# First layer of a two-layer attention block: TensorE's order within a window row regrouped, ScalarE's copies ordered to match

## Chip, cores, metric

One core of one Trainium2 chip. The metric is the device time of one launch in microseconds (us).

## Reference

The input is 32 images of 56 x 56 x 192 floats. Two layers are applied, each to a group-normalized input and each with a residual. The second ("outlook attention") is untouched by the change. The first is shifted-window attention with 7 x 7 windows and 6 heads of 32 channels:

```python
x = x + _L0_conv_ref(_gn(x), qkv_weight, qkv_bias, proj_weight, proj_bias, rel_bias_table)
# inside _L0_conv_ref, per window of N = 49 tokens:
qkv = xw @ qkv_weight.T + qkv_bias
q = q * head_dim ** (-0.5)
attn = jnp.einsum('whnd,whmd->whnm', q, k) + rel_bias[None] + mask
attn = jax.nn.softmax(attn, axis=-1)
out = jnp.einsum('whnm,whmd->whnd', attn, v)
out = out @ proj_weight.T + proj_bias
```

## The kernel before

The kernel runs the first layer over all images (function `window_layer`), then the second (`outlook_layer`). The first works in **window rows**: 8 rows per image, 256 in all, each 8 windows (392 tokens) wide, held as 4 pairs of windows, numbered p = 0 to 3, in two halves (pairs 0, 1 and pairs 2, 3). Rows are software-pipelined: one step finishes row r ("attend": from probabilities to output) and starts row r + 1 ("front": from normalized input to probabilities). Each engine has its own program, whose order is written out by hand in `pe_step`, `dve_step`, `act_step` and a loop for GpSimd; each works through its list strictly in order, and the lists meet at semaphores (`wait_ge`; `past` and `at` are wrappers of it).

What the stages are, with the lines of the profile:

- `pe_qk` (L240): queries and keys of row r + 1, 3 blocks n = 0, 1, 2 in the two banks QK[0] and QK[1]. Block n = 0 waits until `dve_residual` (L420) of the row before has read the projection out of QK[0] (`res_done[0]`), block 1 the same for QK[1], block 2 for ScalarE's `act_q` (L251).
- `pe_v` (L274): values of row r + 1, in halves 0 and 1, into the bank VB. ScalarE's `act_v` (L298) copies half 1, VectorE's `dve_v` (L292) half 0; half 1 waits for the copy of half 0.
- `pe_turn` (L367): transposes of the probabilities of pair p into one of two banks PT; ScalarE's `act_turned` (L392) copies them into one of two buffers `pt`.
- `pe_logits` (L311): logits of one half of row r + 1. VectorE then does `dve_bias` (L320) and `dve_centre` (L333 maximum, L336 subtraction) on that half.
- `pe_attend` (L385): probabilities by values for pair p, into the one bank OB. After two pairs ScalarE's `act_outputs` (L398, L399) copies that half of OB into `o`.
- `pe_proj` (L410, L412): the projection. It waits for both halves of `o` (`o_ready`) and writes QK[0], then QK[1].
- VectorE's order in a step is: keys L264, values L292, bias and centring of half 0, bias and centring of half 1, in some rows statistics of the next image (L98), residual L420 twice, sum L350 of the new probabilities and reciprocal L353, measurements L430.
- ScalarE's order in a step is: L251, L254, L257, the copies of turned probabilities and outputs, the normalization L227 of a later row, values L298, exponential L343 (which waits for the centring of both halves). GpSimd then scales the probabilities (L358), for which the next step's first transpose waits.

Of an image's 8 steps j = 0 to 7, steps 2 to 5 have the statistics L98 (two rows each) on VectorE before the residual. Step 6 has two small matmuls (L109, L127) and a square root on ScalarE with a table load (L137), followed by a short VectorE computation (L144, L146) for which L227 waits. The last image has none of these.

The matmuls are of two shapes: L240, L274, L367, L410 and L412 load a stationary tile of 96 or 128 columns, L311 and L385 one of 64 columns, which is placed in one half of the columns of the array.

The part of `pe_step` that is reordered stood like this (with `front` and `attend` true, the usual case):

```python
pe_turn 0, pe_turn 1 | pe_logits half 0 | pe_attend 0 | pe_turn 2 | pe_attend 1 | pe_turn 3
| pe_logits half 1 | pe_attend 2, pe_attend 3 | pe_v half 1 | pe_proj
```

Of the kernel before, what the change touches and what calls it, by code (L numbers as in the profile page):

```python
# [53 lines left out]
def at(eng, sem, value):  # L54

    if isinstance(value, int) and value <= 0:
        return
    eng.wait_ge(sem, value)
# [7 lines left out]
def past(eng, sem, value):  # L66


    at(eng, sem, value + 1)
# [83 lines left out]
def window_layer(nc, x_in, x1, mv1, w_qkv, w_proj, b_proj, rel, mask, gmat_d, kmask_d, ident_d):  # L153
    with ExitStack() as ctx:
# [75 lines left out]
        def pe_qk(pe, r, s):  # L230

            pe.wait_ge(xn_ready, 2 * (r + 1))
            for n in range(3):
                if n < 2:
                    past(pe, res_done[n], r - 1)
                else:
                    pe.wait_ge(q_ready, r + 1)
                for kc in range(NC):
                    rows = CH + kc
                    mm = pe.matmul(QK[n % 2][:, 0:ROW], wqkv[0:rows, kc, n * 128:(n + 1) * 128],  # L240
                                   xn[0:rows, s, kc, :, 0:NTOK], start=(kc == 0), stop=(kc == NC - 1))
                mm.then_inc(qk_raw, 1)
# [4 lines left out]
        def act_q(act, r, s):  # L247

            past(act, s_raw, 2 * (r - 1))
            act.wait_ge(qk_raw, 3 * r + 1)  # L250
            act.activation(q[:, s, :, 0:NTOK], windows(QK[0][:, 0:ROW]), ACT.Copy, scale=QSCALE) \  # L251
                .then_inc(q_ready, 1)
            act.wait_ge(qk_raw, 3 * r + 3)
            act.activation(q_rest[0:64, s, :, 0:NTOK], windows(QK[0][0:64, 0:ROW]), ACT.Copy, scale=QSCALE) \  # L254
                .then_inc(rest_ready, 1)
            for h in range(RH):
                act.activation(kbd_rest[HD * h:HD * (h + 1), s, h, :],  # L257
                               QK[0][64 + HD * h:64 + HD * (h + 1), 0:ROW], ACT.Copy).then_inc(rest_ready, 1)
# [9 lines left out]
        def pe_v(pe, r, s, half):  # L268

            at(pe, v_ready[1 - half], 4 * (r + half))  # L270
            for p in range(2):
                for kc in range(NC):
                    rows = CH + kc
                    mm = pe.matmul(VB[:, p * C:(p + 1) * C],  # L274
                                   xn[0:rows, s, kc, 4 * half + 2 * p:4 * half + 2 * p + 2, :]
                                   .rearrange("p w n -> p (w n)"),
                                   wqkv[0:rows, kc, 2 * C:3 * C], start=(kc == 0), stop=(kc == NC - 1))
            mm.then_inc(v_raw, 1)
# [21 lines left out]
        def pe_logits(pe, r, s, half):  # L300

            pe.wait_ge(k_ready, r + 1)
            pe.wait_ge(rest_ready, (1 + RH) * (r + 1))
            at(pe, s_biased, 2 * r + half)
            for p in range(2):
                for stationary, moving, cols in ((q, kbd, slice(0, QH * NTOK)),
                                                 (q_rest, kbd_rest, slice(QH * NTOK, HEADS * NTOK))):
                    for w in range(2):
                        win = 4 * half + 2 * p + w
                        rows, keys = slice(64 * w, 64 * w + 64), slice(win * NTOK, (win + 1) * NTOK)  # L310
                        mm = pe.matmul(SB[p][rows, cols], stationary[:, s, win, :], moving[:, s, :, keys],  # L311
                                       start=True, stop=True)
            mm.then_inc(s_raw, 1)
# [47 lines left out]
        def pe_turn(pe, r, s, p):  # L361

            if p == 0:
                pe.wait_ge(prob_ready, r + 1)
            past(pe, pt_ready, 4 * r + max(p - 1, 0))
            for hp in range(3):
                mm = pe.transpose(PT[p % 2][:, hp * 128:(hp + 1) * 128],  # L367
                                  prob[:, s, p, 2 * hp:2 * hp + 2, :].rearrange("p h m -> p (h m)"),
                                  ident[:, :])
            mm.then_inc(pt_raw, 1)  # L370

        def pe_attend(pe, r, s, p):

            past(pe, pt_ready, 4 * r + p + 1)
            if p == 0:
                for half in range(2):
                    pe.wait_ge(v_ready[half], 4 * (r + 1))
            if p % 2 == 0:
                past(pe, o_ready, 2 * r + p // 2)
            for w in range(2):  # L380
                col = (2 * (p % 2) + w) * NTOK
                for hp in range(3):
                    rows = 64 * (hp % 2)
                    cols = col + (hp // 2) * (ROW // 2)
                    mm = pe.matmul(OB[rows:rows + 64, cols:cols + NTOK], vbd[:, s, 2 * p + w, hp, :],  # L385
                                   pt[:, p % 2, hp, 64 * w:64 * w + NTOK], start=True, stop=True)
            mm.then_inc(pv_done, 1)

        def act_turned(act, r, p):
            past(act, pt_raw, 4 * r + p + 1)  # L390
            past(act, pv_done, 4 * r + max(p - 1, 0))
            act.activation(pt[:, p % 2, :, :].rearrange("p h n -> p (h n)"), PT[p % 2][:, 0:384],  # L392
                           ACT.Copy).then_inc(pt_ready, 1)

        def act_outputs(act, r, s, half):
            past(act, pv_done, 4 * r + 2 * half + 2)
            lo, hi = half * (ROW // 2), (half + 1) * (ROW // 2)
            act.activation(o[:, s, 0, lo:hi], OB[:, 0:ROW // 2], ACT.Copy)  # L398
            act.activation(o[0:64, s, 1, lo:hi], OB[0:64, ROW // 2:ROW], ACT.Copy).then_inc(o_ready, 1)  # L399

        def pe_proj(pe, r, s, k_after):
            past(pe, o_ready, 2 * (r + 1))
            for c in range(NC):
                if k_after and c == 0:
                    pe.wait_ge(rest_ready, (1 + RH) * (r + 2))
                elif k_after:
                    pe.wait_ge(k_ready, r + 2)
                else:
                    past(pe, res_done[c], r)
                pe.matmul(QK[c][0:CH, 0:ROW], wp_sb[:, 0, c * CH:(c + 1) * CH], o[:, s, 0, :],  # L410
                          start=True, stop=False)
                pe.matmul(QK[c][0:CH, 0:ROW], wp_sb[:, 1, c * CH:(c + 1) * CH], o[:, s, 1, :],  # L412
                          start=False, stop=True).then_inc(proj_raw, 1)
# [36 lines left out]
        def pe_step(pe, r, s, attend=True, front=True, statistics=None):  # L450
            if front:
                pe_qk(pe, r + 1, 1 - s)
            if statistics is not None:
                stats.mean_mm(pe, statistics)
            if front:
                pe_v(pe, r + 1, 1 - s, 0)
            if attend:
                pe_turn(pe, r, s, 0)
                pe_turn(pe, r, s, 1)
            if front:  # L460
                pe_logits(pe, r + 1, 1 - s, 0)
            if attend:
                if statistics is not None:
                    stats.var_mm(pe, statistics)
                    pe.wait_ge(stats.step, statistics * STAT_STEPS + 23)
                pe_attend(pe, r, s, 0)
                pe_turn(pe, r, s, 2)
                pe_attend(pe, r, s, 1)
                pe_turn(pe, r, s, 3)
            if front:  # L470
                pe_logits(pe, r + 1, 1 - s, 1)
            if attend:
                pe_attend(pe, r, s, 2)
                pe_attend(pe, r, s, 3)
            if front:
                pe_v(pe, r + 1, 1 - s, 1)
            if attend:
                pe_proj(pe, r, s, front)

        def dve_step(dve, r, s, attend=True, front=True, last_row=0, statistics=None, measure=None):  # L480
# [22 lines left out]
        def act_step(act, r, s, attend=True, front=True, image=None, statistics=None):  # L503

            if front:
                act_q(act, r + 1, 1 - s)
            if attend:
                act_turned(act, r, 0)
                act_turned(act, r, 1)
                act_turned(act, r, 2)  # L510
                act_outputs(act, r, s, 0)
                act_turned(act, r, 3)
            if statistics is not None:
                stats.root(act, statistics)
            if attend:
                act_outputs(act, r, s, 1)
            if image is not None:
                act_norm(act, r + 2, image, s)
            if front:
                act_v(act, r + 1, 1 - s)  # L520
                act_exp(act, r + 1, 1 - s)
# [815 lines left out]
```

## Time and profile before

| | |
|---|---|
| median of 3 runs | 7950.88 us (7947.93 to 7953.17) |
| the profiled execution | 7947.97 us, span on the core 7946.2 us |
| granted TensorE clock, mean | 0.995 |
| busy: PE, PEld, DVE, ACT, POOL | 7674.3, 5867.1, 5891.0, 4120.0, 1553.4 us |

PE is TensorE's matmul side and PEld its weight loads, DVE is VectorE, ACT is ScalarE, POOL is GpSimd, SP is SyncE. The first layer takes the first half of the span, roughly 3970 us; VectorE has its 338 residual operations of L420 in the window from 1000 to 3700 us, two per window row, so 169 rows. Each fp32 matmul of the program appears as two matmul records (the transposes as one).

### The profile page before, as it was taken

Reading aid. Unit: us, or ns where it says so; the run is one execution under the profiler, and the core shown is the slowest. Engines: PE = TensorE matmul, PEld = TensorE weight load, DVE = VectorE, ACT = ScalarE, POOL = GpSimd, SP = SyncE. Lnnn points to the kernel's source line nnn. Section 1 sums busy time; section 2 is a strip of 40 time slices with the busy share of each in tenths; the row PEclk is TensorE's granted clock in tenths of the full one; section 3 lists DMA queues with packets and bytes.
Section 4 is the critical chain, followed back from the end, with each engine's and each line's share of the span. In section 5 each row is a group of like instructions: output and inputs, shape, how many; then the busy total and the mean of one; then the engine's idle time right before and its main releaser. Section 6 shows DMA issues by size and latency. Waiting matters only on the chain. (4 is left out here: it accounts for less than half of the span.)

```text
span 7946.2 us, 193906 instructions
## 1 busy us (share of the span) xinstructions
PE 7674.3 (97%) x74372; PEld 5867.1 (74%) x74372; DVE 5891.0 (74%) x8561; ACT 4120.0 (52%) x8995; POOL 1553.4 (20%) x1298
## 2 busy tenths in 40 slices
PE   7999999999999999999988999999999999999999
PEld 5777777777777777777766787787788778778777
DVE  6878787888878787888866667667767676766675
ACT  4555555555555555555544454445445445545543
POOL 1111111111111111111112222222222222222222
PEclk9999999999999999999998999999999999999999
DMA  1110101011111101011111122112212212221221
GB/s 41 38 48 24 48 24 48 24 48 33 40 46 26 48 24 48 24 48 31 42 36 55 49 70 75 57 56 75 67 47 73 75 53 60 75 66 48 75 70 48
DMA packets 95559, 394.69 MB, mean 50 GB/s; under 512 B 14066, under 2 KB 14962, under 8 KB 88883
## 3 DMA queue, kind: packets, MB, share of 16 engines
q1 hardware_dynamic: 95026, 387.29, 17.4%
q8 instruction: 372, 6.09, 0.3%
q14 instruction: 161, 1.31, 0.1%
HBM read 233.09 MB, written 154.14 MB: 49 GB/s over the span
## 5 line engine op out<-in xcount | busy, mean ns | idle before, releaser
L944 DVE STREAM_TRANSPOSE t<-z 96x2784 f32<-96x2784 f32 x384 | 1168.7, 3062 | 519.1 <-PE l_bank L979 436.4
L979 PE MATMUL l_bank<-t,v 96*32 96x87 f32 x21504 | 1322.6, 366 | 16.1 <-DVE t L944 16.1
L955 PEld LDWEIGHTS l_bank<-wv,xn 96*96 96x96 f32 x14336 | 1235.2, 165 | 88.5 <-ACT v L963 45.1
L955 PE MATMUL l_bank<-wv,xn 96*96 96x96 f32 x14336 | 1271.9, 249 | 29.4 <-ACT v L963 29.4
L979 PEld LDWEIGHTS l_bank<-t,v 96*32 96x32 f32 x21504 | 1132.3, 134 | 183.9 <-issue 35.9
L358 POOL TENSOR_TENSOR prob<-prob,rtotal 128x1176 f32<-128x1176 f32 x256 | 559.1, 2184 | 3568.4 <-DVE rtotal L353 3568.4
L240 PE MATMUL l_bank<-xn,wqkv 96*128 96x392 f32 (+1 forms) x3072 | 1080.0, 498 | 45.4 <-ACT q L251 41.8
L938 ACT ACTIVATE z<-a 32x252 f32<-32x252 f32 (+1 forms) x2304 | 928.6, 403 | 372.9 <-DVE t L944 189.6
L240 PEld LDWEIGHTS l_bank<-xn,wqkv 96*128 96x128 f32 (+1 forms) x3072 | 569.5, 189 | 532.8 <-ACT q L251 61.9
L274 PE MATMUL l_bank<-wqkv,xn 96*128 96x192 f32 (+1 forms) x4096 | 781.7, 332 | 0.0
L988 ACT ACTIVATE o<-l_bank 96x435 f32<-96x435 f32 (+1 forms) x768 | 384.9, 510 | 731.3 <-PE l_bank L979 729.7
L392 ACT ACTIVATE pt<-l_bank 128x384 f32<-128x384 f32 x1024 | 474.4, 489 | 525.1 <-PE l_bank L367 524.9
L1039 PE MATMUL l_bank<-y,wp 96*96 96x392 f32 x2048 | 734.7, 517 | 7.4 <-POOL y L1025 7.4
L274 PEld LDWEIGHTS l_bank<-wqkv,xn 96*128 96x128 f32 (+1 forms) x4096 | 673.3, 189 | 78.3 <-issue 0.6
L1015 POOL COPY y<-o 96x784 f32<-96x784 f32 x256 | 323.5, 1293 | 1857.0 <-ACT o L988 1857.0
L385 PE MATMUL l_bank<-pt,vbd 128*64 128x49 f32 x12288 | 606.2, 226 | 16.8 <-DVE var_l L132 16.5
L320 DVE TENSOR_TENSOR logit<-l_bank,bias 128x294 f32<-128x294 f32 x1024 | 427.4, 459 | 262.5 <-PE l_bank L311 259.9
L1039 PEld LDWEIGHTS l_bank<-y,wp 96*96 96x96 f32 x2048 | 328.4, 162 | 394.0 <-issue 386.2
L385 PEld LDWEIGHTS l_bank<-pt,vbd 128*64 128x64 f32 x12288 | 548.5, 137 | 63.1 <-issue 62.7
L963 ACT ACTIVATE v<-l_bank 96x480 f32<-96x480 f32 (+1 forms) x768 | 396.0, 537 | 342.5 <-PE l_bank L955 338.5
L311 PE MATMUL l_bank<-kbd,q 128*64 128x196 f32 x4096 | 538.6, 341 | 30.7 <-DVE kbd L264 29.3
L420 DVE SCALAR_TENSOR_TENSOR x<-l_bank,bp,x 96x392 f32 x512 | 316.5, 618 | 310.3 <-PE l_bank L412 310.3
(96 smaller groups left out, 10378.2 us busy)
## 6 DMA issues: line engine op xcount, KB each, us to landing
rows<-x_scratch SPq DMA_DIRECT2D x512, 294.0 KB, 3.6
x<-in_x SPq DMA_DIRECT2D x32, 2352.0 KB, 13.0
x_scratch<-x SPq DMA_DIRECT2D x32, 2352.0 KB, 10.6
out<-rows SPq DMA_DIRECT2D x256, 294.0 KB, 3.0
wqkv<-in_w_qkv SPq DMA_DIRECT2D x1, 436.5 KB
wa<-in_w_a SPq DMA_DIRECT2D x1, 364.5 KB, 3.4
mask_sb<-in_mask SPq DMA_DIRECT2D x1, 196.0 KB
rel_sb<-in_rel SPq DMA_DIRECT2D x1, 147.0 KB
```

The costliest lines, as they stand in the source:

```text
L240: mm = pe.matmul(QK[n % 2][:, 0:ROW], wqkv[0:rows, kc, n * 128:(n + 1) * 128], xn[0:rows, s, kc, :, 0:NTOK], start=(kc == 0), stop=(kc == ...
L274: mm = pe.matmul(VB[:, p * C:(p + 1) * C], xn[0:rows, s, kc, 4 * half + 2 * p:4 * half + 2 * p + 2, :] .rearrange("p w n -> p (w n)"), wqk ...
L311: mm = pe.matmul(SB[p][rows, cols], stationary[:, s, win, :], moving[:, s, :, keys], start=True, stop=True)
L320: add = dve.tensor_tensor(logit[:, 2 * half + p, :, :].rearrange("p h m -> p (h m)"), SB[p][:, 0:HEADS * NTOK], bias[:, last_row, 2 * half ...
L358: pool.tensor_tensor(pr, pr, rtotal[:, :].unsqueeze(2).broadcast_to([128, PAIRS * HEADS, NTOK]), ALU.mult).then_inc(prob_ready, 1)
L385: mm = pe.matmul(OB[rows:rows + 64, cols:cols + NTOK], vbd[:, s, 2 * p + w, hp, :], pt[:, p % 2, hp, 64 * w:64 * w + NTOK], start=True, st ...
L392: act.activation(pt[:, p % 2, :, :].rearrange("p h n -> p (h n)"), PT[p % 2][:, 0:384], ACT.Copy).then_inc(pt_ready, 1)
L938: act.activation(diagonal, src, ACT.Copy).then_inc(z_ready if p0 else z_begun, 1)
L944: dve.transpose(t[:, hs % TSLOTS, :], z[:, hs % ZSLOTS, :]).then_inc(t_ready, 1)
L955: mm = pe.matmul(VB[kb % 2][0:CH, k * CH:(k + 1) * CH], xn[:, s, kc, f, 2 * row:2 * row + K, :].rearrange("p r x -> p (r x)"), wv[:, kc, c ...
L979: mm = pe.matmul(OB[kb][32 * h:32 * h + 32, k * TC:(k + 1) * TC], v[:, row, HD * h:HD * (h + 1)], turned[:, :, row], start=True, stop=True)
L1039: mm = pe.matmul(proj_bank(row, c), wp_sb[:, kc, c * CH:(c + 1) * CH], y[:, kc, first:first + WIN, SHIFT + 1:RAS] .rearrange("p r (w n) -> ...
```

## The change

TensorE, in the step's attention part: attend 1 moves ahead of turn 2, so that attend 0 and 1 stand together; turns 2 and 3 stand together; the second half of the values moves from after attend 3 to right behind turn 3, ahead of the second half of the logits. The projection then follows attend 3 directly. ScalarE copies the first half of the outputs before it copies the turned probabilities of pair 2. No instruction is added or removed, and no wait is changed.

```diff
                 pe_attend(pe, r, s, 0)
+                pe_attend(pe, r, s, 1)
                 pe_turn(pe, r, s, 2)
-                pe_attend(pe, r, s, 1)
                 pe_turn(pe, r, s, 3)
             if front:
+                pe_v(pe, r + 1, 1 - s, 1)
                 pe_logits(pe, r + 1, 1 - s, 1)
             if attend:
                 pe_attend(pe, r, s, 2)
                 pe_attend(pe, r, s, 3)
-            if front:
-                pe_v(pe, r + 1, 1 - s, 1)
-            if attend:
                 pe_proj(pe, r, s, front)
...
                 act_turned(act, r, 0)
                 act_turned(act, r, 1)
+                act_outputs(act, r, s, 0)
                 act_turned(act, r, 2)
-                act_outputs(act, r, s, 0)
                 act_turned(act, r, 3)
```

## Rows read from the trace of the kernel before

**Rows 1.** The page: span, and busy time of each engine (part 1).
```profile
span 7946.2 us, 193906 instructions
...
PE 7674.3 (97%) x74372; PEld 5867.1 (74%) x74372; DVE 5891.0 (74%) x8561; ACT 4120.0 (52%) x8995; POOL 1553.4 (20%) x1298
```

**Rows 2.** Waits, 1000 to 3700 us: who waited, for whom, total us, times, longest.
```profile
PEld l_bank L240 <- DVE x L420: 32.7, 84, 0.6
```

**Rows 3.** Timeline of POOL: start, length, instruction, count, idle before and releaser.
```profile
2028.93 2.19 POOL L358 TENSOR_TENSOR prob<-prob,rtotal 128x1176 f32<-128x1176 f32 x1 [13.10 <-DVE rtotal L353]
...
2156.72 2.18 POOL L358 TENSOR_TENSOR prob<-prob,rtotal 128x1176 f32<-128x1176 f32 x1 [13.10 <-DVE rtotal L353]
```

**Rows 4.** Timeline, TensorE (PE, PEld) in one step of the pipeline.
```profile
2014.98 1.47 PE L274 MATMUL l_bank<-wqkv,xn 96*128 96x192 f32 x8
...
2016.28 0.82 PE L367 MATMUL l_bank<-ident,prob 128*128 128x128 f32 x6
...
2017.03 0.20 PEld L311 LDWEIGHTS l_bank<-kbd,q 128*64 128x64 f32 x4 [0.17 <-issue]
...
2018.00 0.57 PEld L385 LDWEIGHTS l_bank<-pt,vbd 128*64 128x64 f32 x12
...
2020.18 0.20 PEld L311 LDWEIGHTS l_bank<-kbd,q 128*64 128x64 f32 x4 [0.17 <-issue]
...
2021.15 1.03 PEld L385 LDWEIGHTS l_bank<-pt,vbd 128*64 128x64 f32 x24
2021.23 1.08 PE L385 MATMUL l_bank<-pt,vbd 128*64 128x49 f32 x24
...
2022.24 1.28 PEld L274 LDWEIGHTS l_bank<-wqkv,xn 96*128 96x128 f32 x8
...
2023.66 0.82 PE L410 MATMUL l_bank<-o,wp_sb 128*96 128x392 f32 x2
```

**Rows 5.** Timeline, same step: ScalarE, VectorE, and TensorE at the next step's start.
```profile
2019.21 0.49 ACT L392 ACTIVATE pt<-l_bank 128x384 f32<-128x384 f32 x1 [1.45 <-PE l_bank L367]
...
2021.45 0.84 DVE L320 TENSOR_TENSOR logit<-l_bank,bias 128x294 f32<-128x294 f32 x2 [0.71 <-PE l_bank L311]
...
2022.35 0.33 ACT L398 ACTIVATE o<-l_bank 128x196 f32<-128x196 f32 x1 [1.57 <-PE l_bank L385]
2022.58 0.32 ACT L399 ACTIVATE o<-l_bank 64x196 f32<-64x196 f32 x1
...
2023.81 1.96 DVE L98 BATCH_NORM_STATS2 bn_l<-x  x4
...
2025.69 0.61 DVE L420 SCALAR_TENSOR_TENSOR x<-l_bank,bp,x 96x392 f32 x1
...
2026.44 4.21 PE L240 MATMUL l_bank<-xn,wqkv 96*128 96x392 f32 x12
```

**Rows 6.** Timeline, the step before it, which has no statistics L98.
```profile
2008.37 0.82 PE L410 MATMUL l_bank<-o,wp_sb 128*96 128x392 f32 x2
...
2010.06 0.62 DVE L420 SCALAR_TENSOR_TENSOR x<-l_bank,bp,x 96x392 f32 x1 [1.46 <-PE l_bank L412]
2010.11 1.21 ACT L343 ACTIVATE prob<-logit 128x1176 f32<-128x1176 f32 x1
...
2011.01 4.13 PE L240 MATMUL l_bank<-xn,wqkv 96*128 96x392 f32 x12
2011.86 1.36 DVE L350 TENSOR_REDUCE total<-prob 128x24 f32<-128x1176 f32 x1
```

**Rows 7.** Timeline, the end of step 5 and step 6 of an image.
```profile
2076.92 0.24 PEld L109 LDWEIGHTS l_bank<-mv_l,gmat 96*96 96x96 f32 x2 [0.51 <-DVE mv_l L104]
...
2087.93 1.33 ACT L227 ACTIVATE xn<-x,norm_l 96x392 f32 x2 [1.80 <-DVE norm_l L146]
...
2093.60 0.96 PEld L240 LDWEIGHTS l_bank<-xn,wqkv 96*128 96x128 f32 x4 [1.91 <-ACT q L251]
```

## The prediction

> **What bounds the kernel now.** I read the page first [rows 1]: TensorE's matmul side is busy for 97% of the span, VectorE for 74%. That says only that TensorE is the engine to follow; its busy time can't say what a change of order is worth. So I went to the timeline of the first layer. GpSimd's scaling comes once per window row, and the same row of two images is 2156.72 - 2028.93 = 127.79 us apart [rows 3], about 16 us per row. In the steps without statistics TensorE's stream has no hole at all: the projection's first matmul is at 2008.37, its eight matmuls take 8 x 0.33 us, and the next step's queries start at 2011.01, 2.64 us later [rows 6]. In the four steps per image with statistics, TensorE's weight load waits for VectorE's residual: 84 times in 2700 us, which is four in each of 21 images [rows 2], but by little: there queries start at 2026.44 where the stream alone would have had them at 2023.66 + 2.64 = 2026.30 [rows 4, 5]. So TensorE bounds every step, and VectorE (logits, bias, centring, statistics, residual, then TensorE's queries) is a second chain that is level with it in half of them. Whatever lengthens either is paid.
>
> **What the change does to TensorE's own stream.** No matmul goes or comes. The gain can only lie at the places where the stream passes from 128- or 96-column tiles to 64-column tiles and back. There the trace shows a break: the first weight load of the logits waits 0.17 us, at 2017.03 and 2020.18 [rows 4], where inside a block loads run ahead of the matmuls. Before, there are three 64-column blocks per step (logits 0 with attend 0; attend 1; logits 1 with attends 2 and 3), after, two. The sum, by starts of weight loads:
> - Before, from attend 0 (2018.00) to logits 1 (2020.18) are 2.18 us, for attend 0, turn 2, attend 1, turn 3.
> - After, that stretch holds attends 0 and 1 together, then turns 2 and 3 with the second values. The attends cost what attends 2 and 3 cost now, 2022.24 - 2021.15 = 1.09 us. For the rest the trace has the same content in the other order: values half 0 and turns 0 and 1, from the first matmul at 2014.98 to the load of the logits at 2017.03, 2.05 us. Entered from a 64-column block, its first load is exposed: values half 1 take 2023.66 - 2022.24 = 1.42 us from load to the projection's matmul, values half 0 take 2016.28 - 2014.98 = 1.30, so 0.12 more. Together 1.09 + 2.05 + 0.12 = 3.26 us.
> - So logits 1 start 3.26 - 2.18 = **1.08 us later**, although 1.30 us or so of values were put ahead of them: about 0.2 us per step is saved at the borders. With no wait anywhere the projection would start at 2018.00 + 3.26 + 0.97 (logits, 2021.15 - 2020.18) + 1.09 + 0.12 = 2023.44 instead of 2023.66, a saving of 0.22 us per step.
>
> The Trainium skill says under "TensorEngine Tiling (Array Packing)", Key Properties, that changing the tiling mode, not just the tile, drains TensorE. The break above is what it describes, and it speaks for this change: by that rule alone the time falls (third rival below).
>
> **First new wait: the projection on ScalarE.** The projection needs both halves of `o`, and ScalarE can copy the second only after attend 3. Before, this lies under the second values: attend 3 ends at 2021.23 + 1.08 = 2022.31, ScalarE starts at 2022.35 and ends at 2022.58 + 0.32 = 2022.90 [rows 4, 5], and TensorE is at work on values until 2023.66. That cover is what the change takes away. After: attend 2 loads at 2018.00 + 3.26 + 0.97 = 2022.23, attend 3 ends 1.16 us later (2022.31 - 2021.15) at 2023.39, the copies end 0.59 us later at 2023.98, and with a hop of 0.04 us (as between matmul and ScalarE at 2022.31 to 2022.35) and the exposed load of 0.12 the projection starts at 2024.14. Against 2023.66 that is **+0.48 us** per step. The wait itself is some 0.7 us long, less the 0.22 saved. Behind it on TensorE stand the projection and the whole next step.
>
> **Second: VectorE gets logits 1 later.** It now idles 0.71 us ahead of bias 1 at 2021.45; after, 1.08 us more. From there to the first residual it has no hole in a step with statistics: 2025.69 - 2021.45 = 4.24 us, and TensorE's queries start 0.75 us after that residual's start (2026.44 - 2025.69) [rows 5]. After: 2022.53, 2026.77, 2027.52, so **+1.08 us** for a step with statistics. TensorE alone would be there at 2024.14 + 2.64 = 2026.78; it then idles for 0.74 us. In a step without statistics VectorE idles 1.46 us ahead of the residual [rows 6], which covers the 1.08; there the 0.48 of TensorE stands.
>
> **Third: the exponential and what follows.** ScalarE's second output copy moves by 1.08 us, and with it normalization, values copy and exponential, which follow without a hole. Without statistics: the exponential ends at 2010.11 + 1.21 + 1.08 = 2012.40, and the sum L350, now at 2011.86, moves by 0.54 us. GpSimd's scaling moves with it. It ends now at 2028.93 + 2.19 = 2031.12, and the first transpose it feeds comes 2016.28 - 2011.01 = 5.27 us after the queries, at 2026.44 + 5.27 = 2031.71 [rows 3 to 6]. In the step without statistics the same distances leave about 0.3 us of room, and 0.54 against 0.48 takes 0.06 of it. I cost this at nothing; uncovered, it would be the second rival.
>
> **Steps 5 and 6 of an image.** In step 6 normalization already waits 1.80 us for VectorE's L146, which comes after centring 1, and TensorE's third query block waits for ScalarE's L251 behind it [rows 7]. All of this hangs on logits 1: +1.08. At the end of step 5 TensorE already waits 0.51 us for VectorE's L104 [rows 7], and VectorE's chain moves by less there, since its second residual now waits for TensorE anyway; between 0.57 and 1.08, I take 0.8.
>
> **ScalarE's order.** Output copy 0 goes ahead of turned copy 2. After, attend 1 ends at about 2018.00 + 1.16 = 2019.16 and the copy at 2019.75; turned copies 2 and 3 (0.49 each [rows 5]) are done by 2020.8, attend 2 needs them at 2022.23. Hidden by 1.4 us; and this is also so in the earlier waits of turn 2, turn 3 and the second values, whose inputs (copies of turns 0 and 1, first values) are ready before 2018.3.
>
> **Sum.** Per image: three steps without statistics 3 x 0.48 = 1.44; steps 2 to 4, 3 x 1.08 = 3.24; step 5, 0.8; step 6, 1.08; together 6.56 us. Times 31 images, 203.4; the last image has no statistics, 8 x 0.48 = 3.8. Total +207 us. The profiled execution took 7947.97 us (its span is 1.8 us less) and becomes 8155; the median of the runs is 2.9 us higher, so I say 8158 us, 2.6% slower. The second layer is unchanged. The unknown is the border cost. If the regrouping saved nothing at all, logits 1 would be 1.30 later and every step loses 0.22 more: 0.22 x 256 = 56, 8214. If it saved twice as much, 8102.
>
> **Rivals.**
> - Only the wait on ScalarE counts, because VectorE makes up its lateness (its instructions would have to run closer, or the residual wait be softer than read): 256 x 0.48 = 123 us, 8074 us. For it: the wait for the residual is only 0.15 us of lost time now. Against it: the 4.24 us in VectorE's chain have no hole. 8%.
> - The exponential and GpSimd's chain decides in the steps without statistics too, so that all move by 1.08: 3 x 0.6 x 31 = 56 more, 8214 us. It decides as soon as the chain moves by over 0.3 us more than TensorE. 12%.
> - Faster: the borders decide. The two new waits vanish if ScalarE's copy and VectorE's residual are not what they seem to wait for, and each step gains 0.22 us: 256 x 0.22 = 56 us, 7895 us. It takes the projection's first matmul to come within 1.09 + 0.12 us of attend 2's load; the copy's 0.55 us and its place behind attend 3 in the wait of `pe_proj` speak against that. 5%.
> - The reordering has no effect in the end, as the border gain and a shorter wait balance in the steps without statistics and elsewhere VectorE's chain has unseen room: 7951 us. 3%.
>
> **Chances and range.** Forecast 72%, with its own range 8102 to 8214. Deep chain 12%, ScalarE alone 8%, faster 5%, no change 3%. The range for 8 in 10 takes the forecast's bounds and the deep chain, a little wider for both at once: 8085 to 8230. A measurement of this kernel can tell about 0.2% from no change: slower by more 92%, within 3%, faster 5%.
>
> **What would show it.** In the profile after: the projection's load (L410) waits for ScalarE's L399 in every step, some 0.7 us; L274's half 1 follows turn 3 without a break; bias 1 (L320) idles about 1.8 us for the logits; in steps 2 to 5 queries (L240) wait for the residual (L420) for about 0.7 us; the same row of two images lies 134.4 us apart. If L410 shows no wait for ScalarE, my first step is wrong. If the steps with and without statistics grow alike, the second is wrong; if the second values still end a 1.4 us stretch by themselves, the border sum is.

## The result and the profile after

| | before | after |
|---|---|---|
| median | 7951.99 us (4 runs) | 8147.35 us (8146.59 to 8148.68, 4 runs) |
| ratio, 95% interval | | 1.0247 [1.0234, 1.026] |
| span of the profiled execution | 7946.2 us | 8145.4 us |

The change makes the kernel 195 us slower; the forecast said 207 slower (8158 us), in a range of 8085 to 8230. The page of the kernel after, span and busy time, against [rows 1]:

```profile
span 8145.4 us, 193906 instructions
...
PE 7625.6 (94%) x74372; PEld 5829.4 (72%) x74372; DVE 5888.6 (72%) x8561; ACT 4094.6 (50%) x8995; POOL 1555.0 (19%) x1298
```

TensorE's busy time even falls by 49 us while the span grows by 199: the same 74372 matmul records, less time with work in flight, more waiting. So the view to read next is the one of waits. For the kernel after, 1000 to 3700 us (161 window rows; who waited, for whom, total us, times, longest):

```profile
DVE logit L320 <- PE l_bank L311: 329.7, 281, 2.3
...
PE l_bank L410 <- ACT o L399: 102.1, 161, 0.6
...
PEld l_bank L240 <- DVE x L420: 56.5, 81, 1.2
...
PE l_bank L240 <- DVE x L420: 45.7, 80, 0.6
...
PE l_bank L240 <- ACT q L251: 27.9, 20, 1.4
PE l_bank L311 <- DVE kbd L264: 22.8, 21, 1.1
```

L410's wait for L399 is new and comes in every step, 161 times at 0.63 us. L240's wait for the residual, 84 short ones of a weight load before [rows 2], now also stops the matmuls, 80 times, that is in four steps of each image, at 0.57 us. The last two rows, once per image each, had these two lines before:

```profile
PE l_bank L240 <- ACT q L251: 27.0, 21, 1.3
...
PE l_bank L311 <- DVE kbd L264: 20.0, 21, 1.0
```

They grew from 1.29 to 1.40 us and from 0.95 to 1.09. Another wait of the queries is new: in step 6 their matmuls wait 0.26 us for ScalarE's normalization L227 (the first line of that kind stands below, at 2055.07).

How much each kind of step grew can be read from the starts of the queries (L240), which end a step on TensorE. Timeline of PE of the kernel before, the ends of steps 4, 5, 6, 7, 0, 1 and 2:

```profile
2057.39 4.21 PE L240 MATMUL l_bank<-xn,wqkv 96*128 96x392 f32 x12
...
2072.81 4.23 PE L240 MATMUL l_bank<-xn,wqkv 96*128 96x392 f32 x12
...
2089.51 2.81 PE L240 MATMUL l_bank<-xn,wqkv 96*128 96x392 f32 x8
...
2107.22 4.13 PE L240 MATMUL l_bank<-xn,wqkv 96*128 96x392 f32 x12
...
2123.52 4.13 PE L240 MATMUL l_bank<-xn,wqkv 96*128 96x392 f32 x12
...
2138.80 4.13 PE L240 MATMUL l_bank<-xn,wqkv 96*128 96x392 f32 x12
...
2154.23 4.20 PE L240 MATMUL l_bank<-xn,wqkv 96*128 96x392 f32 x12
```

And of the kernel after, the ends of steps 4, 5, 6, 7, 0, 1, 2 and 3:

```profile
2021.20 4.21 PE L240 MATMUL l_bank<-xn,wqkv 96*128 96x392 f32 x12 [0.62 <-DVE x L420]
...
2037.64 4.23 PE L240 MATMUL l_bank<-xn,wqkv 96*128 96x392 f32 x12 [0.53 <-DVE x L420]
...
2055.07 2.91 PE L240 MATMUL l_bank<-xn,wqkv 96*128 96x392 f32 x8 [0.26 <-ACT xn L227]
...
2073.39 2.81 PE L240 MATMUL l_bank<-xn,wqkv 96*128 96x392 f32 x8
...
2090.22 4.13 PE L240 MATMUL l_bank<-xn,wqkv 96*128 96x392 f32 x12
...
2105.90 4.13 PE L240 MATMUL l_bank<-xn,wqkv 96*128 96x392 f32 x12
...
2122.36 4.20 PE L240 MATMUL l_bank<-xn,wqkv 96*128 96x392 f32 x12 [0.62 <-DVE x L420]
...
2138.80 4.23 PE L240 MATMUL l_bank<-xn,wqkv 96*128 96x392 f32 x12 [0.53 <-DVE x L420]
```

A record that had waited begins with its weight load, so what its length has over the undisturbed one (4.13 for 12, 2.81 for 8) is added to its start: 2057.47, 2072.91, 2154.30 before; 2021.28, 2037.74, 2055.17, 2122.43, 2138.90 after. The distances, after less before: step 5 16.46 - 15.44 = 1.02; step 6 17.43 - 16.60 = 0.83; step 7 18.22 - 17.71 = 0.51; step 0 16.83 - 16.30 = 0.53; step 1 15.68 - 15.28 = 0.40; step 2 16.53 - 15.50 = 1.03. Steps 7, 0 and 1, which have no statistics, make 1.44 us. The whole image is read from GpSimd's scaling, as in [rows 3]:

```profile
2093.06 2.18 POOL L358 TENSOR_TENSOR prob<-prob,rtotal 128x1176 f32<-128x1176 f32 x1 [14.72 <-DVE rtotal L353]
...
2227.22 2.19 POOL L358 TENSOR_TENSOR prob<-prob,rtotal 128x1176 f32<-128x1176 f32 x1 [14.71 <-DVE rtotal L353]
```

134.16 us instead of 127.79, so 6.37 more, and 4.93 of them lie in steps 2 to 6. Times 31 images, 197.5 of the 199 us.

One step with statistics of the kernel after (step 3), TensorE's timeline, to be laid beside [rows 4] (attend 0 loads at 2129.43 here, at 2018.00 there):

```profile
2129.43 1.04 PEld L385 LDWEIGHTS l_bank<-pt,vbd 128*64 128x64 f32 x24
...
2130.52 0.64 PEld L367 LDWEIGHTS l_bank<-ident,prob 128*128 128x128 f32 x6
2130.52 0.88 PE L367 MATMUL l_bank<-ident,prob 128*128 128x128 f32 x6
...
2131.12 1.28 PEld L274 LDWEIGHTS l_bank<-wqkv,xn 96*128 96x128 f32 x8
2131.23 1.47 PE L274 MATMUL l_bank<-wqkv,xn 96*128 96x192 f32 x8
...
2132.63 0.20 PEld L311 LDWEIGHTS l_bank<-kbd,q 128*64 128x64 f32 x4 [0.23 <-issue]
...
2133.60 1.03 PEld L385 LDWEIGHTS l_bank<-pt,vbd 128*64 128x64 f32 x24
2133.68 1.08 PE L385 MATMUL l_bank<-pt,vbd 128*64 128x49 f32 x24
...
2135.40 0.24 PEld L410 LDWEIGHTS l_bank<-o,wp_sb 128*96 128x96 f32 x2 [0.76 <-ACT o L399]
2135.40 0.90 PE L410 MATMUL l_bank<-o,wp_sb 128*96 128x392 f32 x2 [0.63 <-ACT o L399]
...
2136.14 0.82 PE L412 MATMUL l_bank<-o,wp_sb 128*96 128x392 f32 x2
2136.14 0.16 PEld L412 LDWEIGHTS l_bank<-o,wp_sb 128*96 128x96 f32 x1 [0.17 <-issue]
```

And VectorE and ScalarE of the same step, beside [rows 5]:

```profile
2133.90 0.84 DVE L320 TENSOR_TENSOR logit<-l_bank,bias 128x294 f32<-128x294 f32 x2 [1.74 <-PE l_bank L311]
...
2134.80 0.33 ACT L398 ACTIVATE o<-l_bank 128x196 f32<-128x196 f32 x1 [2.83 <-PE l_bank L385]
2135.03 0.32 ACT L399 ACTIVATE o<-l_bank 64x196 f32<-64x196 f32 x1
...
2138.14 1.14 DVE L420 SCALAR_TENSOR_TENSOR x<-l_bank,bp,x 96x392 f32 x2
```

Attends 0 and 1 and turns 2 and 3 now run as blocks, and the second values follow the turns without a new border. Logits 1 load 3.20 us after attend 0, 2.18 before. Attend 3 ends at 2133.68 + 1.08 = 2134.76, the copy pair runs from 2134.80 to 2135.35, and the projection's load stands at 2135.40 with nothing under it. VectorE waits 1.74 us for logits 1 and then runs to its residual in 2138.14 - 2133.90 = 4.24 us, exactly as before. The queries (2138.80 above) then wait 0.53 us behind the end of the last projection record. Counted from the place where the stream would have had them, it is more: the eight matmuls from 2135.48 on would put them at 2135.48 + 2.64 = 2138.12, they come at 2138.90, so 0.78 us are lost (the prediction had 0.74).

A step without statistics, the end of step 0, beside [rows 6]:

```profile
2087.51 0.90 PE L410 MATMUL l_bank<-o,wp_sb 128*96 128x392 f32 x2 [0.63 <-ACT o L399]
...
2089.28 0.62 DVE L420 SCALAR_TENSOR_TENSOR x<-l_bank,bp,x 96x392 f32 x1 [0.83 <-PE l_bank L412]
```

VectorE still has 0.83 us in hand here (1.46 before), and TensorE goes from the projection to the queries (2090.22 above) without a hole. Between logits 1 and the queries only the wait at L410 is paid.

### The profile page after: what moved, and what is told of

The parts are those of the page before. It is cut to its first block and busy times, and to the rows that moved or that the text cites. A ratio compares the mean times of both kernels' runs of the same rounds, so it can differ in the third digit from the quotient of the medians.

```text
span 8145.4 us, 193906 instructions
## 1 busy us (share of the span) xinstructions
PE 7625.6 (94%) x74372; PEld 5829.4 (72%) x74372; DVE 5888.6 (72%) x8561; ACT 4094.6 (50%) x8995; POOL 1555.0 (19%) x1298
## 5 line engine op out<-in xcount | busy, mean ns | idle before, releaser
L240 PE MATMUL l_bank<-xn,wqkv 96*128 96x392 f32 (+1 forms) x3072 | 1083.2, 499 | 127.3 <-DVE x L420 70.9
L240 PEld LDWEIGHTS l_bank<-xn,wqkv 96*128 96x128 f32 (+1 forms) x3072 | 567.0, 189 | 632.9 <-issue 90.0
L274 PE MATMUL l_bank<-wqkv,xn 96*128 96x192 f32 (+1 forms) x4096 | 755.0, 326 | 0.0
L398 ACT ACTIVATE o<-l_bank 128x196 f32<-128x196 f32 x512 | 171.1, 334 | 1109.8 <-PE l_bank L385 1109.8
L410 PE MATMUL l_bank<-o,wp_sb 128*96 128x392 f32 x1024 | 440.4, 512 | 162.3 <-ACT o L399 162.3
L385 PE MATMUL l_bank<-pt,vbd 128*64 128x49 f32 x12288 | 555.6, 225 | 16.9 <-DVE var_l L132 16.9
L385 PEld LDWEIGHTS l_bank<-pt,vbd 128*64 128x64 f32 x12288 | 530.1, 137 | 20.1 <-issue 19.4
```

The costliest lines, as they stand in the source:

```text
L274: mm = pe.matmul(VB[:, p * C:(p + 1) * C], xn[0:rows, s, kc, 4 * half + 2 * p:4 * half + 2 * p + 2, :] .rearrange("p w n -> p (w n)"), wqk ...
```

## Experiments

All medians are compared with the kernel before run beside them (7952 to 7953 us).

**e1: the values put back, the rest of the change kept.**

```diff
             if front:
-                pe_v(pe, r + 1, 1 - s, 1)
                 pe_logits(pe, r + 1, 1 - s, 1)
...
                 pe_attend(pe, r, s, 3)
+            if front:
+                pe_v(pe, r + 1, 1 - s, 1)
+            if attend:
                 pe_proj(pe, r, s, front)
```

> The changed kernel with the second values put back behind attend 3; everything else of the change stays (attends 0 and 1 together, turns 2 and 3 together, ScalarE's order). Two-waits theory (the loss comes from moving the values alone; the regrouping saves at the tile borders): attends 0 and 1 plus turns 2 and 3 take about 1.09 + 0.85 = 1.94 us up to logits 1 instead of 2.18, so 0.24 us less per step, and L410 waits for no ScalarE copy: 7952 - 61 = 7890 us, faster than before. Rival (regrouping saves nothing, or the later copies of turns 2 and 3 hold attend 2): 7950 to 8000. Rival (the loss lies in the regrouping, not in the values): above 8050.

Measured: 7879.16 us, ratio 0.9908 [0.9891, 0.9924]: 74 us **faster** than before. Its TensorE timeline in one step:

```profile
2015.32 1.03 PEld L385 LDWEIGHTS l_bank<-pt,vbd 128*64 128x64 f32 x24
...
2016.41 0.64 PEld L367 LDWEIGHTS l_bank<-ident,prob 128*128 128x128 f32 x6
...
2017.22 0.20 PEld L311 LDWEIGHTS l_bank<-kbd,q 128*64 128x64 f32 x4 [0.17 <-issue]
...
2018.19 1.04 PEld L385 LDWEIGHTS l_bank<-pt,vbd 128*64 128x64 f32 x24
...
2019.28 1.28 PEld L274 LDWEIGHTS l_bank<-wqkv,xn 96*128 96x128 f32 x8
...
2020.53 0.33 PEld L410 LDWEIGHTS l_bank<-o,wp_sb 128*96 128x96 f32 x2
2020.69 0.82 PE L410 MATMUL l_bank<-o,wp_sb 128*96 128x392 f32 x2
...
2021.35 0.82 PE L412 MATMUL l_bank<-o,wp_sb 128*96 128x392 f32 x2
```

Attend 0 to logits 1 takes 1.90 us (2.18 before), and attend 0 to the projection 2020.69 - 2015.32 = 5.37 instead of 5.66: 0.29 us less per step, and 0.29 x 256 = 74. Whole images say slightly less: the same queries (step 6) start at 2055.07 and 2180.67 here, 125.60 us apart, which is 2.19 less than before or 0.27 a step, and the span is 68 us shorter (7878.2 to 7946.2). The whole loss of the change lies in the moved values; its regrouping alone is a gain. This is the third rival's mechanism (7895 us) taken by itself, and it is worth a little more than was read. 7890 had been expected.

**e2: only the values moved, turns and attends in the old alternation.**

```diff
             if front:
+                pe_v(pe, r + 1, 1 - s, 1)
                 pe_logits(pe, r + 1, 1 - s, 1)
...
-            if front:
-                pe_v(pe, r + 1, 1 - s, 1)
-            if attend:
                 pe_proj(pe, r, s, front)
```

> The kernel before with one edit: the second values stand ahead of logits 1, with turns and attends in their old alternation. Two-waits theory: logits 1 start about 1.26 to 1.3 us later than before, all step types lose some 0.24 us more than in the changed kernel: 8147 + 61 = about 8205 us. Rival that borders are free: same as the changed kernel, 8147.

Measured: 8220.47 us, 1.0336 [1.0319, 1.0353], 15 us over the 8205 expected, which had priced the borders at 61. Against the changed kernel 73 us more, the same size as in e1: the regrouping is worth 73 to 74 us whether the values stand early or late. Two separate effects add up: +268 us for the values, -73 for the borders, +195 together.

**e3: the values cut in two.** `pe_v` takes the pairs to do; pair 0's stand ahead of logits 1, pair 1's ahead of the projection.

```diff
             if front:
-                pe_v(pe, r + 1, 1 - s, 1)
+                pe_v(pe, r + 1, 1 - s, 1, (0,))
                 pe_logits(pe, r + 1, 1 - s, 1)
...
                 pe_attend(pe, r, s, 3)
+            if front:
+                pe_v(pe, r + 1, 1 - s, 1, (1,))
+            if attend:
                 pe_proj(pe, r, s, front)
```

> The changed kernel with the second values cut in two: pair 0's four matmul records (0.66 us) stay ahead of logits 1, pair 1's go behind attend 3, ahead of the projection. Two-waits theory: the 0.63 us wait of L410 for L399 is just covered, so steps without statistics run like e1 (0.24 us less than before); VectorE gets logits 1 about 0.36 us later than before, so steps with statistics lose 0.36 us against before, step 6 too: per image 3 x (-0.24) + 5 x 0.36 = +1.1 us, 7952 + 34 = about 7985 us. Rival that only the wait on ScalarE counts: 8 x (-0.24), about 7895. Rival that only VectorE's chain counts: half of the loss of the changed kernel, 8050.

Measured: 7982.28 us, 1.0038 [1.0023, 1.0052]. 3 us from the forecast, and between the two rivals that count one wait alone (7895 and 8050): with the projection's wait covered, the steps that VectorE holds still lose. Its trace has no wait of L410 for L399 any more, and step 1 takes 2027.75 - 2012.73 = 15.02 us (15.28 before), step 2 2043.63 - 2027.75 = 15.88 (15.50 before), by query starts with the same correction.

**e4 and e5: VectorE's chain shortened, in the changed kernel and in the one before.** Both leave work out: the statistics are taken over 49 of a row's 392 elements, so the normalization and the result are not those of the reference.

```diff
-                      lambda i, row, c: x[:, bass.ds((i * NWIN + row) % (2 * NWIN), 1), c, :]
+                      lambda i, row, c: x[:, bass.ds((i * NWIN + row) % (2 * NWIN), 1), c, 0:NTOK]
```

> The changed kernel with the statistics of the next image (L98) taken over 49 of the 392 elements of a row, which changes the normalization and takes some 1.5 us off VectorE's chain in steps 2 to 5. Two-waits theory: L240 no longer waits for L420 in these steps, which then cost as much as those without statistics: about 0.6 + 0.15 us less each, 4 x 0.7 x 31 = 87 us, 8060 us. Only-ScalarE rival: VectorE doesn't hold, no more than 20 us fall, 8130. Deep-chain rival (exponential and GpSimd decide): little falls as well, above 8110, and L367 waits for POOL in these steps.

> The kernel before with the same shortened statistics (L98 over 49 of 392 elements of a row, which changes the normalization). Two-waits theory: VectorE's chain costs only 0.15 us in each of the four steps there, and part of the 0.51 us wait at L109: 4 x 0.15 x 31 = 19 us, up to 35, so 7915 to 7935 us, a third or less of what the same edit gives in the changed kernel. Rival that shorter statistics help both alike: about 87 us, 7865.

Measured: after 8052.5 us (1.0125), 95 us less than the changed kernel; before 7925.67 us (0.9967 [0.9954, 0.9979]), 26 us less. So 69 us of the 195 go with VectorE's hold on the queries, and 127 (8052.5 - 7925.67) are left without it. Steps 2 to 5 then take 15.68 us (2057.28 to 2072.96 in e4, step 2), 0.40 more than the 15.28 of e5 (2011.77 to 2027.05). That 0.40 is the projection's wait, which stood behind VectorE's hold, so the loss does not simply divide between the two. Step 6 still grows by 17.81 - 16.76 = 1.05: there the normalization hangs on logits 1. In e4 no wait of TensorE's matmuls for the residual is left in the view of waits, and the one for L399 stands unchanged.

**e11: the same hold removed with nothing left out.** One of a step's two rows of statistics moves into the gap in which VectorE waits for logits 1.

```diff
                     dve_centre(dve, r + 1, half)
+                    if half == 0 and measure is not None:
+                        image, row = measure
+                        dve.wait_ge(x_loaded, 16 * (image + 1))
+                        stats.rows(dve, image, (row,))
...
                 image, row = measure
-                dve.wait_ge(x_loaded, 16 * (image + 1))
-                stats.rows(dve, image, (row, row + 1))
+                stats.rows(dve, image, (row + 1,))
```

> The changed kernel, nothing left out: one of the two rows of statistics (L98, 0.98 us) moves into the gap of 1.74 us in which VectorE waits for logits 1 in steps 2 to 5. Two-waits theory: VectorE's chain from logits 1 to the residual is 0.98 us shorter, L240 no longer waits for L420 in these steps, and about as much is gained as by the short statistics less what those gave before (95 - 26 = 69 us), up to 95: 8050 to 8080 us. Rival that moving work within VectorE gives nothing: 8147.

Measured: 8057.7 us (1.0133), 90 us less than the changed kernel, nearly all that e4 gave, and that with VectorE doing all its work: it was the place of the work, between logits 1 and the residual, that held TensorE, not its amount. Set against the 18 us that the same edit gives without the early values (e12), 72 us are the change's own, close to the 69 of e4 and e5.

**e9 and e10: ScalarE's last output copy made later,** in the changed kernel and in the one before.

```diff
             act.activation(o[:, s, 0, lo:hi], OB[:, 0:ROW // 2], ACT.Copy)
+            if half == 1:
+                act.activation(spare[:, s, :], OB[:, 0:ROW // 2], ACT.Copy)
```

> The changed kernel with one ScalarE copy more (196 columns into a spare buffer, some 0.23 us by the spacing of L398 and L399) ahead of the last output copy of every step. Two-waits theory: only steps 0, 1 and 7 are held by the projection's wait for ScalarE, so 3 x 0.23 x 31 + 8 x 0.23 = 23 us more than the changed kernel, 8170 us; in steps 2 to 5 TensorE idles 0.53 us ahead of L240 anyway, in step 6 ScalarE idles 1.8 us ahead of L227. Only-ScalarE rival: every step pays, 0.23 x 256 = 59 us, 8206. Rival that the wait is not on the path: 8147.

> The same extra ScalarE copy in the kernel before. Theory: the second values cover it (TensorE reaches the projection 0.6 us after the copies end), so no difference over 16 us, 7952. Rival that ScalarE is on the path before already: up to 59 us more.

Measured: after 8169.24 us, 22 us more than the changed kernel; before 7950.46 us, ratio 1.0 [0.999, 1.0009]. The projection's wait is on the path after and not before, and it decides only in some of the steps: if all had paid, it would have been 59 us (23 had been expected for the steps that VectorE does not hold). The waits of e9 show it: the projection's matmuls wait 0.85 us instead of 0.63, and the queries' wait for the residual shrinks from 0.57 to 0.35, by the same 0.22.

**e6: ScalarE's order undone alone** in the changed kernel (turned copy 2 ahead of output copy 0).

> The changed kernel with ScalarE's order undone alone: turned copy 2 ahead of output copy 0. All theories but one: same, 8147, since the copies of turns 2 and 3 end over 1 us ahead of attend 2 in both orders. Rival (the copy order carries part of the loss): differs by over 16 us.

Measured: 8147.7 us, the changed kernel's 8147.35. The second half of the diff does nothing here.

**e7 and e8: logits 1 ahead of turns 2 and 3.** e7 has the values behind attend 3, e8 has them cut in two as in e3, with pair 0's behind turn 3.

```diff
                 pe_attend(pe, r, s, 1)
+            if front:
+                pe_logits(pe, r + 1, 1 - s, 1)
+            if attend:
                 pe_turn(pe, r, s, 2)
                 pe_turn(pe, r, s, 3)
             if front:
-                pe_v(pe, r + 1, 1 - s, 1)
-                pe_logits(pe, r + 1, 1 - s, 1)
+                pe_v(pe, r + 1, 1 - s, 1, (0,))   # e8 only
...
                 pe_attend(pe, r, s, 3)
+            if front:
+                pe_v(pe, r + 1, 1 - s, 1)         # in e8 pair 1 alone, (1,)
```

> As e1 (second values behind attend 3), and logits 1 moved ahead of turns 2 and 3, right behind attend 1: VectorE gets them some 0.8 us earlier. Attend 2 then follows turn 3 at once and waits for ScalarE's copies of turns 2 and 3. Two-waits theory: attend 2 waits about 0.2 us and attend 3 some 0.2 more, which takes back the 0.24 saved; VectorE's chain leaves the critical path (0.15 us in four steps) and step 6 gains up to 0.8: 7890 to 7950 us.

> As e7, but the second values cut in two: pair 0's behind turn 3 (covers the copies of turns 2 and 3), pair 1's behind attend 3 (covers the output copy). Two-waits theory: both of ScalarE's copies are covered, VectorE's chain starts 0.8 us earlier than before: 8 x 0.24 us from the borders, 4 x 0.15 from VectorE's hold, up to 0.8 in step 6: 7952 - 61 - 19 - 0 to 25 = 7847 to 7872 us, faster than both kernels. Rival that any value matmul ahead of the second attends costs: slower than e1.

Measured: e7 7995.86 us (1.0055), e8 7921.46 us (0.9963 [0.9949, 0.9977]). Both missed, upwards: 7890 to 7950 and 7847 to 7872 had been expected. One step of e8, TensorE:

```profile
2033.91 1.03 PEld L387 LDWEIGHTS l_bank<-pt,vbd 128*64 128x64 f32 x24
...
2035.09 0.20 PEld L313 LDWEIGHTS l_bank<-kbd,q 128*64 128x64 f32 x4 [0.15 <-DVE logit L322]
...
2036.25 0.64 PEld L369 LDWEIGHTS l_bank<-ident,prob 128*128 128x128 f32 x6
...
2037.71 1.01 PEld L387 LDWEIGHTS l_bank<-pt,vbd 128*64 128x64 f32 x24 [0.23 <-issue]
...
2040.21 0.82 PE L414 MATMUL l_bank<-o,wp_sb 128*96 128x392 f32 x2
```

From attend 0 to the projection's second bank (L412 there, L414 here) e8 takes 2040.21 - 2033.91 = 6.30 us, e1 2021.35 - 2015.32 = 6.03. Two terms make the 0.27: logits 1 wait 0.15 us for bias 0 to free their bank, so attends 0 and 1 take 1.18 instead of 1.09; and logits followed by transposes take 1.16 where logits followed by attends take 0.97. Neither was in the expectation, which priced a border alike wherever it stands. e7 has the same two terms, and ScalarE adds a third:

```profile
2059.62 1.13 PE L385 MATMUL l_bank<-pt,vbd 128*64 128x49 f32 x24 [0.33 <-ACT pt L392]
```

Attend 2 waits 0.33 us for the turned copies; 0.2 had been expected there, and 0.2 more at attend 3, which did not come.

**e12: e1 with the statistics apart,** the edit of e11 on top of e1.

> e1 (regrouped, second values behind attend 3) with one row of statistics moved between the two halves' bias, as in e11. There VectorE waits only 0.42 us for logits 1, so bias 1 starts 0.56 us later and the residual 0.42 us earlier. Theory: the 0.15 to 0.23 us that steps 2 to 5 still lose to VectorE's residual goes, 7879 - 0.2 x 4 x 31 = about 7855 us. Rival that the later bias 1 delays the exponential and gives it back: 7879 or more.

Measured: 7860.86 us, 0.9886 [0.9869, 0.9902], the fastest of all, 91 us under the kernel before and 286 under the changed one. The 18 us gained over e1 are what VectorE's residual still cost there; about 7855 had been expected.

## Why the prediction was right, and where its terms were off

- **Borders.** Forecast: 0.22 us per step saved. Measured: 0.27 to 0.29 (e1), and medians that differ by 73 to 74 us (e1, e2) instead of 56. In the changed kernel attend 0 to logits 1 is 3.20 us, not 3.26, and the exposed load at the projection costs 0.90 - 0.82 = 0.08, not 0.12; by these two terms its stream alone would have saved 0.32. The rule of the Trainium skill ("TensorEngine Tiling (Array Packing)", Key Properties: a change of the tiling mode drains TensorE) names the direction; the trace agrees with the direction. The sign of it is not the 0.17 us that the prediction read [rows 4]: a load of L412, behind matmuls of the same shape, has the same 0.17 (2136.14). It is that at a border the first load starts together with the matmuls (transposes behind attends, both at 2130.52), where otherwise it starts ahead of them (values behind transposes, 2131.12 and 2131.23). Values and transposes differ in kind and not in column count, so what goes with the break here is the change of column count. As a forecast of the whole change the rule would have had the wrong sign.
- **Projection on ScalarE.** Forecast: +0.48 us against before. Measured: attend 0 to L412 is 2136.14 - 2129.43 = 6.71 us. Before, L412 stands 0.66 us (two records of 0.33) behind the 2023.66 of L410 [rows 4], so 6.32 after attend 0; +0.39. The wait itself was sized right (0.63 from attend 3's end to the copies' end and a hop; measured 2134.76 to 2135.40, 0.64); the 0.09 are the borders' two terms (0.06 + 0.04, rounded). e9 and e10 show that it is on the path after and was covered before.
- **VectorE's chain.** Forecast: +1.08 us in steps with statistics. Measured: 1.03 in step 2, and it is the later logits alone (3.20 - 2.18 = 1.02), with the 4.24 us behind them unchanged. Shown by e11.
- **Exponential, keys and GpSimd at nothing.** Nearly right. Steps 0, 1 and 7 were to lose 3 x 0.48 = 1.44 us and lost 0.53 + 0.40 + 0.51 = 1.44, but the terms differ: 0.39 or 0.40 in each is the projection's wait, and step 0 loses 0.14 more at the logits' wait for the keys (0.95 to 1.09), step 7 0.11 more at the queries' wait for ScalarE's L251 (1.29 to 1.40). Both are this chain coming later (in step 7, L251 stands behind normalization, values copy and exponential without a hole), which I had costed at nothing; the projection's term was too high by as much. That the total is right to the last digit is chance. GpSimd's scaling stayed covered, with less room than thought: in step 1 it ends 0.45 us ahead of the first transpose before (2013.64 + 2.19 to 2016.28) and 0.32 after, so 0.13 were used and not 0.06. The deep-chain rival (8214), every step by 1.08, falls with these steps.
- **Steps 2 to 6.** Forecast: 3.24 + 0.8 + 1.08 = 5.12 us; measured 4.93. Over 31 images that is 6 of the 12 us by which the forecast of the loss was high (207 against 195). The sum hides two misses that cancel. Steps 2 to 4 were sized 3.24 and measured 3.08, as the delay of logits 1 was 1.02 and not 1.08. Step 5 was sized 0.8 on the argument that the second residual would wait for TensorE; it grew by 1.02, like the others. Step 6 was sized 1.08 and grew by 0.83: there TensorE's wait for VectorE's L104, 0.51 us at the load of L109 before [rows 7], is gone from the view of waits, and L109's matmuls come 3.97 us behind the queries instead of 4.10, so 0.13 of the delay is taken up. The rest of the difference is not traced. That these two steps nearly cancel (0.22 more, 0.25 less) is luck. Of the other 6 us the last image and the differences of the medians from the profiled executions (199 against 195) make the most.
- **ScalarE's order at nothing.** Right (e6, 0.35 us of difference).
- **The rivals.** "Only ScalarE" (8074) is refuted by e4 and e11, "faster" (7895) and "no effect" by the result; e1 shows that "faster" had a true gain and overlooked the two new waits and what hangs on the later logits.

## What to carry to other kernels

Grouping matmuls of one tile shape is worth something, here 0.27 to 0.29 us for the pair of borders removed in each step, but price separately what is moved to bring it about: these values were the cover of ScalarE's last copy and stood behind the logits for which VectorE's long chain waits, and that cost 1.05 us a step on average (268 us / 256). When an engine is busy for 97% of the time, look for what runs beneath each stage before moving it: a stage that nobody waits for is often the one that hides somebody else's work. And keep ahead of everything else what starts the longest chain on another engine.

## What was not expected of the hardware

A border's price depends on what runs ahead of it. Sixteen records of logits (196 and 98 columns) take 0.97 us ahead of attends and 1.16 ahead of transposes (e8), 0.19 more; 24 records of attends (49 columns) take 1.09 ahead of transposes (e1) and, as an estimate, 1.18 - 0.15 = 1.03 us ahead of logits (e8, with the wait for VectorE taken off), 0.06 more. The longer last matmuls may be the reason; no run separated length from kind. The granted clock was 0.994 or 0.995 in every run, so none of the new idle time cost TensorE its 2.4 GHz level.
